# Sorted experts for groups 1 and 2 between the dense rounds of groups 0 and 3

### Which function is being tuned?

```python
x = x + L0_attention(layernorm(x), ctx)          # 16 heads of width 8
def L0_ffn(x):                                   # top 2 of 8 experts, hidden 256
    t = x * rsqrt(mean(x * x) + 1e-6) * norm_weight
    logits = t @ gate_w.T
    scores, idx = top_k(logits, 2)
    w = softmax(scores)
    for e in range(8):
        acc += combine[:, e] * (gelu(t @ W1[e].T + B1[e]) @ W2[e].T + B2[e])
    return acc
x = x + L0_ffn(layernorm(x))
x = x + L1_attention(layernorm(x), ctx, mask)    # causal
x = x + L1_ffn(layernorm(x))                     # ternary weights, 8-bit activations
```

### Which lines change?

Dense are now groups 0 and 3, sorted are groups 1 and 2, and the tiles run between the two dense parts. The best two experts are found first for groups 1 and 2, then the tokens' places, then the scaling of x, and then the best two for all 16 batches. The gathers of the sorted results go out during the rounds of group 3, two in each, into the buffer that held the sorted rows. Group 1 is added and its queries are made there; group 2 is added in the second attention. The keys are split in rounds 3, 4, 6 and 7 (before: 7, 9, 11 and 12).

```diff
-DENSE = 2
-ROUNDS = DENSE * E
-SORTED = B - DENSE * G
+DENSE_GROUPS = (0, 3)
+FIRST = G
+SORTED = 2 * G
+ROUNDS = 2 * E
+ORDER = (1, 2, 0, 3)
-PROJECTED = {2: 2, 4: 3}
+PROJECTED = {1: 2, 4: 3}
...
 # experts, SyncE: after store_keys(0..3) and load_sorted(0..3), which stay first
-            queries.store(sp, 0)
-            sp.wait_ge(k_stored, 16 * K_PARTS * NG)
-            sp.wait_ge(queries.stored[0], 16 * PARTS)
-            for b in range(SLOTS):
-                load_rows(sp, c, 1, b, b)
             load_sorted(4)
             store_sorted(0)
             load_sorted(5)
             for k in range(1, 4):
                 store_sorted(k)
-            queries.store(sp, 1)
+            queries.store(sp, 0)
             for k in range(4, QUADS):
                 store_sorted(k)
+            sp.wait_ge(k_stored, 16 * K_PARTS * NG)
+            sp.wait_ge(queries.stored[0], 16 * PARTS)
+            for b in range(SLOTS):
+                load_rows(sp, c, 1, b, b)
...
 # experts, GpSimd
-                    pool.wait_ge(h_done, (b + 2) * M + 1)
+                    pool.wait_ge(h_done, b * M + 1)
...
+            for r in range(QUAD):
+                pool.wait_ge(c["ys_stored"][r], 16 * len(range(r, QUADS, QUAD)))
+            for b in range(SORTED):
+                for n in range(2):
+                    pool.wait_ge(h_done, (E + b) * M + 1)
+                    row = n * SORTED + b
+                    pool.indirect_dma_start(out=xs[:, row // QUAD, row % QUAD * D:(row % QUAD + 1) * D], ...
+                        .then_inc(c["gathered"][b // G], 16)
+                if b == 5:
                     queries.root(pool, 1)
-                if u == 12:
-                    queries.leave(pool, 1)
+            queries.leave(pool, 1)
...
 # experts, VectorE
-            tokens.scales(dve)
-            ... (16 scalings of x, then the best two of all batches, cnt, diff)
+            dve.wait_ge(g_done, 1)
+            ch.step(dve.tensor_copy(logits[:, FIRST:last, :], of_batches(ps_g, FIRST, last)))
+            best_two(FIRST, last)
             (cnt, places)
             dve.tensor_copy(place[:], spot_f[:]).then_inc(placed, 1)
+            tokens.scales(dve)
+            for b in range(B):
+                dve.tensor_scalar(x_all[:, b, :], ...).then_inc(x_added, 1)
+            dve.wait_ge(g_done, 2)
+            best_two(0, B)
+            dve.tensor_tensor(diff[:], best[:, 1, :], best[:, 0, :], ALU.subtract).then_inc(diff_ex, 1)
...
-                if n in (7, 9, 11, 12):
-                    split_keys((7, 9, 11, 12).index(n))
+                if n in (3, 4, 6, 7):
+                    split_keys((3, 4, 6, 7).index(n))
...
+            for n in range(E, ROUNDS):
+                accumulate(n)
+                if n == E + 4:
+                    add_experts(dve, c, 1, 0)
+                    add_experts(dve, c, 1, 1)
+                    dve.wait_ge(c["added"], 2 * G)
+                    queries.stats(dve, 1)
+                    queries.variance(dve, 1)
+                if n == E + 5:
+                    queries.normalise(dve, 1)
+            queries.split(dve, 1)
...
 # experts, TensorE, after the tiles
+            hidden(E)
+            for n in range(E, ROUNDS):
+                if n + 1 < ROUNDS:
+                    hidden(n + 1)
+                out(n)
+                if n == E + 6:
+                    queries.turn(pe, 1, ps_b[:])
+            pe.wait_ge(queries.copied, 2)
+            queries.project(pe, 1, ps_g[:])
...
 # second attention, SyncE, VectorE and GpSimd
+                queries.store(sp, 1)
-            run(pool, step, {-3: lambda: gather(2, (0, 1)),
-                             -1: lambda: gather(2, (2, 3)),
-                             0: lambda: gather(3, (0, 1)),
-                             1: lambda: (queries.root(pool, 2), gather(3, (2, 3))),
-                             2: lambda: queries.leave(pool, 2),
+            run(pool, step, {0: lambda: queries.root(pool, 2),
+                             1: lambda: queries.leave(pool, 2),
```

More of the change, by code:

```diff
@@ L168, in store_unit, with add_experts @@
     store_parts(sp, c[kind + "_dram"][0], g * G, c["parts"][:, n], K_PARTS if kind == "k" else PARTS, sem)
+def add_experts(dve, c, g, n):
+    gathered, added, order = c["gathered"][g - 1], c["added"], (g - 1) * 2 + n
+    if n == 0:
+        dve.wait_ge(gathered, 16 * 2 * G)
+    wait(dve, added, order * G)
+    yg = c["xs"][:].rearrange("p k (j d) -> p k j d", d=D)
+    for j in range(G):
+        b = g * G + j
+        row = n * SORTED + b - FIRST
+        dve.scalar_tensor_tensor(out=batch_of(c["x"], b), in0=yg[:, row // QUAD, row % QUAD, :], scalar=c["wt"][:, n, b:b + 1],
+                                 in1=batch_of(c["x"], b), op0=ALU.mult, op1=ALU.add).then_inc(added, 1)
 class Queries:
@@ L451, in main_kernel @@
             "mask_dram": nc.dram_tensor("mask_dram", (B, P), BF16).ap(),
+            "xs": sb("xs", [P, QUAD, QUAD * D], F32),
+            "gathered": [ctx.enter_context(nc.semaphore(f"gathered{g}")) for g in range(2)],
+            "added": ctx.enter_context(nc.semaphore("added")),
             "xs_dram": nc.dram_tensor("xs_dram", (TILES * P, D), F32).ap(),
@@ L784, in attention @@
         if layer == 1:
-            causal_done, added = sem("causal_done"), sem("added")
-            gathered = [sem(f"gathered{g}_") for g in range(DENSE, NG)]
-            yg = sb("yg", [P, 2, SORTED, D], F32)
+            causal_done = sem("causal_done")
         tick = sb("tick", [1, NQ], F32)
@@ L1059, in step @@
                 piece.clear()
[L1061 to L1069, removed]
             def query_pieces(*parts):
@@ L1074, in do @@
                     for g, n in parts:
-                        if n == 0 and q < 2:
-                            add_experts(g, q)
+                        if n == 0 and q < 2 and g == 2:
+                            add_experts(dve, c, g, q)
                         if n == 0 and q == 2:
-                            dve.wait_ge(added, (g - DENSE + 1) * 2 * G)
+                            if g == 2:
+                                dve.wait_ge(c["added"], g * 2 * G)
                             queries.stats(dve, g)
@@ L1097, in beside @@
                 piece[:] = [do]
-            run(dve, step, {0: lambda: query_pieces((2, 0)), 1: lambda: query_pieces((2, 1)),
-                            2: lambda: query_pieces((2, 2), (3, 0)), 3: lambda: query_pieces((3, 1)),
-                            4: lambda: query_pieces((3, 2))} if also else {}, beside)
+            run(dve, step, {-1: lambda: query_pieces((2, 0)), 0: lambda: query_pieces((2, 1)),
+                            1: lambda: query_pieces((2, 2)), 2: lambda: query_pieces((3, 0)),
+                            3: lambda: query_pieces((3, 1)), 4: lambda: query_pieces((3, 2))} if also else {}, beside)
         @block.scalar
@@ L1205, in add_bias @@
                 pool.wait_ge(cleared, 4)
[L1207 to L1217, removed]
             def beside(j, g):
@@ L1397, in _ @@
                     leave_keys((b + 1) // 2)
-            queries.root(pool, 0)
-            queries.leave(pool, 0)
             flat = w12[:].rearrange("p e n -> p (e n)")
@@ L1408, in _ @@
                 if u == 3:
+                    queries.root(pool, 0)
+                if u == 12:
+                    queries.leave(pool, 0)
+            for r in range(QUAD):
[4 more added lines that the diff above has]
+                    row = n * SORTED + b
+                    pool.indirect_dma_start(out=xs[:, row // QUAD, row % QUAD * D:(row % QUAD + 1) * D], out_offset=None, in_=c["ys_dram"],
+                                            in_offset=bass.IndirectOffsetOnAxis(ap=place[:, n, b:b + 1], axis=0))\
+                        .then_inc(c["gathered"][b // G], 16)
+                if b == 5:
                     queries.root(pool, 1)
-                if u == 12:
-                    queries.leave(pool, 1)
+            queries.leave(pool, 1)
         @block.vector
@@ L1417, in _, with best_two, spread @@
             tokens.normalise(dve, NG - 1)
-            tokens.scales(dve)
[L1419 to L1422, removed]
-            ch = Chain(dve, top_step, 0)
+            ch = Chain(dve, top_step, 0)
+            dve.wait_ge(rank_ready, 2)
+            def best_two(a, z):
+                many = z - a
+                rank_b = rank[:].unsqueeze(1).to_broadcast([P, many, E])
+                def spread(tile, n):
+                    return tile[:, n, a:z].unsqueeze(2).to_broadcast([P, many, E])
+                for n, lg in enumerate((logits, second)):
+                    ch.step(dve.tensor_reduce(best[:, n, a:z], lg[:, a:z, :], AX_X, ALU.max))
+                    ch.settle()
+                    ch.step(dve.tensor_tensor(eq[:, n, a:z], lg[:, a:z, :], spread(best, n), ALU.is_equal))
+                    ch.settle()
+                    ch.step(dve.tensor_tensor(score[:, n, a:z], eq[:, n, a:z], rank_b, ALU.mult))
```

(120 more changed lines are left out.)

35 lines of the change are left out of this document (18 added, 17 removed).

### What did one profiled run look like?

The page is one execution under the profiler, slowest core; times in us unless marked ns, Lnnn a source line. Parts: engine busy times, 40 slices in busy tenths (PEclk is TensorE's granted clock), DMA queues, the critical chain, the costliest instruction groups (busy, mean ns, idle before and its releaser), DMA issues. The chain is left out here.

```text
span 413.9 us, 10070 instructions
## 1 busy us (share of the span) xinstructions
PE 329.8 (80%) x3320; PEld 247.6 (60%) x3322; DVE 277.2 (67%) x838; ACT 214.1 (52%) x442; POOL 173.8 (42%) x295
## 2 busy tenths in 40 slices
PE   1484788998977999999988878786789889747563
PEld 0352576777766677777687855554557667524442
DVE  5774767888846564346562456669689899457994
ACT  2243356777672674333546613253456566657884
POOL 6326051143525154441324647684355365511432
PEclk9988589999996899999999976698899999876999
DMA  6555963444158000015568331324153231000011
GB/s 195 142 142 120 250 172 128 139 144 132 60 149 281 1 27 25 23 42 114 132 184 235 108 84 42 90 83 126 30 157 117 71 108 61 4 0 0 26 33 44
DMA packets 62871, 41.64 MB, mean 101 GB/s; under 512 B 39192, under 2 KB 53488, under 8 KB 62832
## 3 DMA queue, kind: packets, MB, share of 16 engines
q1 hardware_dynamic: 53360, 36.35, 31.5%
q10 hardware_dynamic: 8448, 2.69, 2.6%
q0 software_dynamic: 1024, 2.10, 1.7%
HBM read 27.16 MB, written 13.50 MB: 98 GB/s over the span
## 5 line engine op out<-in xcount | busy, mean ns | idle before, releaser
L999 DVE TENSOR_REDUCE neg<-ps_s 128x4 f32<-128x512 f32 x128 | 86.1, 685 | 36.2 <-PE ps_s L901 27.2
L1111 ACT ACTIVATE probs<-ps_e 128x512 f32<-128x512 f32 x128 | 75.8, 596 | 59.5 <-PE ps_e L918 53.3
L901 PE MATMUL ps_s<-k_rows,q_rows 96*128 96x128 bf16 x512 | 56.0, 239 | 8.3 <-DVE neg L999 4.3
L918 PE MATMUL ps_e<-q_rows,k_rows 128*128 128x128 bf16 x512 | 52.9, 231 | 4.8 <-DMA q_rows<-neg_t 4.2
L901 PEld LDWEIGHTS ps_s<-k_rows,q_rows 96*128 96x128 bf16 x512 | 41.7, 107 | 23.8 <-issue 13.4
L918 PEld LDWEIGHTS ps_e<-q_rows,k_rows 128*128 128x128 bf16 x512 | 37.7, 104 | 9.2 <-DMA q_rows<-neg_t 5.2
L1518 DVE SCALAR_TENSOR_TENSOR x_all<-ps_ym,comb,x_all 128x128 f32<-128x128 f32 x64 | 17.9, 344 | 31.2 <-PE ps_ym L1631 31.2
L1761 ACT ACTIVATE hid<-ps_h,w 128x512 f32<-128x512 f32 x32 | 21.9, 687 | 32.2 <-PE ps_h L1621 32.1
L932 PE MATMUL ps_pv<-probs,v_aug 128*32 128x128 f32 x1024 | 38.2, 294 | 0.0
L897 PE MATMUL ps_s<-upper,identb 128*128 128x512 bf16 x64 | 27.9, 437 | 10.3 <-DVE neg L999 5.2
L1621 PE MATMUL ps_h<-tok_t,w 128*128 128x512 f32 x64 | 32.4, 631 | 0.0
(11 more groups left out here) (244 smaller groups left out, 695.8 us busy)
## 6 DMA issues: line engine op xcount, KB each, us to landing
k_rows<-k_dram SPq DMA_DIRECT2D x32, 144.0 KB
q_rows<-q_dram SPq DMA_DIRECT2D x32, 144.0 KB
k_rows<-k_dram SPq DMA_DIRECT2D x16, 288.0 KB
q_rows<-q_dram SPq DMA_DIRECT2D x16, 288.0 KB
k_dram<-parts SPq DMA_DIRECT2D x35, 128.0 KB, 2.7
q_dram<-parts SPq DMA_DIRECT2D x18, 128.0 KB, 2.4
w<-in_w SPq DMA_DIRECT2D x8, 257.0 KB, 4.5
xs_dram<-zero SPq DMA_DIRECT2D x1, 1472.0 KB, 10.0
```

The costliest lines, as they stand in the source:

```text
L901: last = pe.matmul(ps_s[:, q % 2, j * P:(j + 1) * P], q_rows[0:ROW_MAX, r, h, :], k_rows[0:ROW_MAX, r, h, :], start=(layer == 0), stop=Tru ...
L918: last = pe.matmul(ps_e[:, q % 2, j * P:(j + 1) * P], k_rows[:, r, h, :], q_rows[:, r, h, :], start=not masked, stop=True, skip_group_chec ...
L999: dve.tensor_reduce(neg[:, s, q * HQ:(q + 1) * HQ], ps_s[:, q % 2, :].rearrange("p (h k) -> p h k", h=HQ), AX_X, ALU.max, negate=True).the ...
L1111: act.activation(probs[:, s, q, :], ps_e[:, q % 2, :], ACT.Exp, scale=SCALE).then_inc(exp_done, 1)
```

### How fast was the old version?

| | us |
|---|---|
| median of 3 executions (413.49 to 414.27) | 413.81 |
| profiled execution, its own time | 415.68 |
| span of its profile | 413.9 |
| busy: PE, DVE, ACT, POOL | 329.8, 277.2, 214.1, 173.8 |
| mean granted TensorE clock, share of full speed | 0.909 |
| expert stage: last matmul of the tiles ends; first matmul of the second attention starts | 240.9; 242.3 |
| maxima laid by SyncE, one batch each: at 308.14, 313.39, 319.09, 326.10, 332.00, 337.21 | 5.8 apart on average |

### What was expected?

PE, busy nearly throughout the expert stage, was the bound: idle time there is added to the end. 16 us added minus 11 gained, plus 5 on 413.8, a little off for lighter DMA: 418 us, between 409 and 424.

### Did it help?

The edit cost 3.6% of the run time.

The changed kernel took 430.55 us (median of 10 executions, 425.62 to 435.79), the kernel before 413.85 us (10 executions, 412.22 to 414.96). The ratio is 1.0362 with a 95% interval of 1.0322 to 1.0402, about 15 us. The executions of the changed kernel spread over 10 us, those of before over 3 us.

The account below looks back on a forecast made before the run.

Parts of the forecast that it names:

- The three places of the cost: TensorE idle behind late `diff` (5 us), before the first tile (8 us), and for group 1's queries at stage end (3 us).
- the four terms: Second attention minus 11 us; late `diff` plus 5, late load of sorted rows plus 8, group 1's queries plus 3.
- the queries: End of the expert stage, after the last matmul: copy, remainder and split of group 1's queries, plus 3 us.
- `diff` at about 154 us, and TensorE about 5 us later: `diff` follows places, 16 scalings and a second search of some 4 us; ScalarE waits before round 2, round 3 about 5 us later.
- Idle time before the first tile: Sorted-row load behind the last key stores: TensorE idle some 9 us, about 1 before; plus 8 us.
- The gain in the attention: First batches of the second attention, gathers gone and half the additions moved: about 9.5 plus perhaps 1.5, minus 11 us.
- the crowding of groups 2 and 3: Second attention: groups 2 and 3 crowd the batches after the first ones; perhaps 1.5 us taken back.
- The first cost: Expert stage: `diff` ready about 154 us instead of 145, so round 3 comes about 5 us later.
- the third: Group 1's queries end the expert stage after the last matmul, with copy, remainder and split: plus 3 us.

### Why was the prediction wrong?

**The main cause.** The change made the kernel 3.6% slower because it left TensorE without work at three places of the expert stage, two of them with a stretch of half clock behind that was not there before, and gained back 13.9 us in the second attention, which was not enough. The largest is that ScalarE's list has the exponential of `diff` behind round 1, and `diff` now comes at 160.9 us instead of 144.9. ScalarE stood 9.5 us for it. With the scaling of x, the second search and `diff` put ahead of VectorE's wait for the ranks, and nothing else changed, the kernel took 421.8 us instead of 430.6 (ratio to before 1.017 instead of 1.036). With the other two waits shortened as well it took 410.6 us, about as fast as before or 1% faster (ratio 0.989, interval 0.982 to 0.995; by the medians of all executions 0.992). So the new order of the experts is not slow in itself.

**The direction and the places were right.** The forecast was slower, by 5 us to 418 us, with a range up to 424; measured were 430.6. The three places of the cost were named. Of the four terms one failed badly, and a second, the queries, measured more than twice its size.

**The step that failed: "`diff` at about 154 us, and TensorE about 5 us later".** Measured: `diff` at 160.9 us, and round 7 15.6 us later than before. Of the 15.6 us, 0.9 come from the stage before, so 14.7 stand against the forecast 5. Three things were missed.

First, `diff` was later. The places were taken to be ready as early as before (147 us), but the ranks came from TensorE only at 149.8 us, and the places at 152.5 us, because the products in front of them ran at half clock until about 148.5 us; before, that had ended near 138 us. The forecast leaves about 3 us for the 16 scalings, and they take 4.20; in the kernel before they lie in VectorE's wait for the gate products and cost nothing, behind the places they lie on the path.

Second, the wait cost more than TensorE's idle time. Of the 9 us by which `diff` was forecast to be late, only 5 were passed on to TensorE. That part was not far off in itself: ScalarE stood 9.5 us, and this reached TensorE, which still had products in hand, as 6.4 us of idle time, so 3.1 us were absorbed. But behind the idle time TensorE's granted clock was 0.50 for some 6 us and the next four products took 3.78 us instead of 1.88. With the wait removed by order alone, the products behind it started 6.5 us earlier and round 7 came 9.4 us earlier: the half clock had taken back what the slack had saved.

Third, the half clock at the head of the stage. The 5.3 us that stay with that wait gone are mostly the lower clock in rounds 0 and 1. In two other traces the clock rose earlier, though no edit touches TensorE's products at this place. With the queries of group 1 made one round earlier, the stretch from the first copy of tokens to round 7 was 4.5 us shorter than in the changed kernel; with all three waits shortened, it was 3.5 us shorter than with `diff` moved alone. Neither stretch of half clock was in the forecast.

**Idle time before the first tile: 8 us forecast, 7.6 us measured.** The sum behind it had the right cause, and its terms were each a little large: the last additions and the last split of keys took 2.8 us (forecast 3), from there to the first load 2.7 us passed (3.6), and from the load to the first copy of a tile 4.3 us (5). Moving the loads past one group of key stores shortened the wait to 4.3 us, and past two groups to nothing, so it was the key stores of the last two groups, not of the last alone, that held the loads. With this wait gone the tiles themselves took 1.5 us less as well, as their first products no longer ran at half clock; the forecast had no such term.

**The queries of group 1 at the end of the stage: 3 us forecast, 7.4 us measured.** The forecast had the copy, the remainder and the split, which took 3.5 us (269.2 to 272.7 us), but not the 2.1 us that TensorE waits for the normalised rows before round 15, nor the turn (0.5 us) and the projection (0.9 us), which stand in TensorE's list around the last round, nor the slightly longer change of stage behind the last split (1.8 us, before 1.4). With the queries of group 1 made one round earlier the trace gave 3.3 us of it back; in the times that is 0.4%, within the interval.

**The gain in the attention: 11 us forecast, 13.9 us measured, at other places.** That the sum came near is in part luck. The forecast took 9.5 us from the three batches between the second and the fifth maxima, which went from 26.9 to 21.6 us, 5.3 us; it took 1.5 us from the next batches, where the three intervals to the eighth maxima went from 27.8 to 21.1 us, 6.8 us. The interval before them gave 1.9 us. The gathers do slow the first batches: without them the kernel before is 6.5 us faster, all of it in the first three intervals (15.9 instead of 23.4 us). The rest of the gain was put down to the crowding of groups 2 and 3 and sized at 1.5 us; it is about 7. Leaving out the eight additions of group 3 as well gave only 2.2 us, about their own time, and the intervals of the two runs overlap. What is left, some 5 us, goes with the spread of the two groups' query steps over more batches, or with TensorE's granted clock between the fourth and the seventh maxima: 0.89 before and 0.83 without gathers, but 1.00 in the changed kernel. Which of the two, no run here tells.

**The range.** Its upper end, 424 us, left 6 us for all misses together. The first cost alone missed by 9.7 us, the third by 4.4; the gain, 2.9 us larger than forecast, gave only a part of it back.

### What carries over to other kernels?

When a change moves work within one engine's list, look for the small instruction further down that another engine has next in its own list, and price the delay of that engine. Slack of a third engine can be lost again: here products in hand absorbed 3.1 us of ScalarE's wait of 9.5 us, and the half clock behind TensorE's idle time cost 2.9 us. Work that is free today because it lies in a wait loses this as soon as it is put behind the wait. A change that is slower by the sum of a few such waits need not be a bad one: with the three waits shortened the kernel was no slower than the kernel before the change, and about 1% faster by the ratio.

### What did the runs show of the hardware?

**A single small instruction held two engines.** In the changed kernel TensorE's products for round 2 ran from 151.5 to 153.4 us, so ScalarE's next activation had its input; yet it stood until 161.1 us for the exponential of 16 numbers per partition, and TensorE 6.4 us behind it. The Trainium skill says of this, in "PSUM — Partial Sum Buffer", section "Engine vs sequencer instructions", that ScalarE, VectorE and GpSimd serve their queues strictly first in, first out. The trace agrees: nothing behind the exponential ran on ScalarE in those 9.5 us.

**The half clock outlasted the idle time, and by different lengths.** Stretches of the changed kernel, PE busy and granted clock (columns: window, its length, busy time and count of each engine, PEclk, share of DMA, GB/s):

```profile
130.00:147.00 17.00, 16.22 (x51) 11.38 (x50) 4.02 (x17) 5.56 (x8) 2.73 (x10) 0.50 0.25 80
147.00:152.00 5.00, 5.00 (x37) 3.72 (x37) 2.01 (x6) 3.55 (x5) 1.16 (x1) 0.85 0.00 0
160.00:167.00 7.00, 3.65 (x5) 1.59 (x6) 5.29 (x22) 4.91 (x8) 1.91 (x2) 0.66 0.00 0
167.00:172.00 5.00, 5.00 (x29) 3.73 (x28) 0.30 (x2) 2.32 (x4) 4.06 (x5) 0.80 0.15 52
203.00:210.00 7.00, 5.50 (x25) 5.13 (x26) 0.00 (x0) 3.25 (x8) 0.00 (x0) 0.50 0.51 146
```

The head of the same stage in the kernel before:

```profile
127.00:137.00 10.00, 9.52 (x32) 7.12 (x33) 6.80 (x32) 4.03 (x5) 3.36 (x12) 0.53 0.60 190
137.00:142.00 5.00, 5.00 (x27) 3.66 (x26) 1.92 (x7) 2.36 (x4) 0.00 (x0) 0.93 0.00 0
```

Between 130 and 147 us PE is busy 16.2 of 17 us and the clock is 0.50, that is 1.2 GHz. Four products for one round of hidden rows took 3.76 us there and 1.88 to 1.96 us at full clock. In the kernel before the half clock in the same stage ends near 138 us, and in the changed kernel near 148.5 us. After TensorE's idle 6.4 us (to 163.4 us) it is 0.50 until about 169 us. After its idle 7.6 us in front of the first tile (to 203.6 us) it is 0.50 again, and four products of the tiles take 1.06 us where 0.61 is usual. The Trainium skill, in "TensorE: Matmul & The Clock Gate", section "What's actually happening", gives 1.2 GHz for an engine that was idle and 2.4 GHz for one that has been kept busy. The two levels and the lower clock after each idle stretch agree; that 17 us of nearly unbroken work stayed at the lower one does not, and here the measurement decides.

**The same products reached round 1 at different times.** From the first copy of tokens to round 1's activation the changed kernel took 15.8 us, the kernel with the queries of group 1 made one round earlier 13.8 us, although that edit is far behind this place; the granted clock rises from 0.50 near 139 us there and near 148.5 us in the changed kernel. This may be one reason why the executions of the changed kernel spread over 10 us; those without a kept trace cannot show it.
